# Dense stage of a graph layer: order of VectorE's first sums, three z tiles opened at the first total, and waits by PSUM bank

**Profiler page.** One profiled execution on the slowest core, in us unless ns is written; L12 is line 12 of the kernel. 1 busy time (PEld: TensorE's weight loads), 2 busy tenths in 40 slices (PEclk: granted clock), 3 DMA queues, 4 the chain that ended last, 5 costly groups with the idle time before them and its releaser, 6 DMA issues.

```text
span 872.4 us, 13894 instructions
## 1 busy us (share of the span) xinstructions
PE 646.7 (74%) x3490; PEld 501.7 (58%) x3490; DVE 709.5 (81%) x2424; ACT 477.1 (55%) x1316; POOL 713.9 (82%) x544
## 2 busy tenths in 40 slices
PE   0576786686866757668778587578519999999996
PEld 0466676675755757667677476567404555555553
DVE  5583999898989889889888587568847999999995
ACT  0545555444444454445445243244116999999996
POOL 7778888888888888888888878877659999999993
PEclk9975766767667686776655555555758999999999
DMA  7997444445444444454443434342253555555532
GB/s 238 405 409 202 92 92 83 81 86 87 87 87 86 76 68 82 86 88 87 87 86 55 83 51 87 51 69 15 11 154 121 185 184 190 177 194 178 196 116 114
DMA packets 76103, 107.44 MB, mean 123 GB/s; under 512 B 36978, under 2 KB 55938, under 8 KB 74242
## 3 DMA queue, kind: packets, MB, share of 16 engines
q1 hardware_dynamic: 40416, 95.55, 32.8%
q0 software_dynamic: 34496, 10.06, 15.6%
q10 hardware_dynamic: 1122, 1.04, 0.4%
HBM read 62.32 MB, written 44.29 MB: 122 GB/s over the span
## 4 chain that ended last, share of the span: by engine, by line
POOL 33%; PE 25%; DMA 17%; issue 13%; DVE 9%; ACT 1%; ACTq 0%; SPq 0%; POOLq 0%; DVEq 0%
POOL sums L457 25%; DMA sums<-arena 11%; POOL arena L443 8%; PE ps L1072 7%; PE ps L1063 7%; PE ps L1067 7%; DMA arena<-in_attr 3%; PE ps L1062 2%; DVE arena L717 2%; DVE ps L700 1%; DVE ps L761 1%; DMA bet<-in_beta 1%; DMA arena<-in_table,arena 1%; DVE ps L778 1%; DMA arena<-sums 1%
## 5 line engine op out<-in xcount | busy, mean ns | idle before, releaser
L457 POOL DMA_INDIRECT sums<-arena x196 | 309.8, 1580 | 69.7 <-issue 58.2
L443 POOL DMA_INDIRECT arena<-in_table,arena x196 | 194.7, 994 | 59.8 <-issue 50.3
L1014 PE MATMUL ps<-arena 128*128 128x196 bf16 x784 | 131.7, 358 | 59.0 <-ACT arena L515 58.9
L1027 PEld LDWEIGHTS ps<-arena 128*128 128x128 f32 x980 | 161.6, 252 | 14.6 <-DVE arena L807 6.4
L1027 PE MATMUL ps<-arena 128*128 128x50 f32 x980 | 155.3, 329 | 6.1 <-DVE arena L807 6.1
L1014 PEld LDWEIGHTS ps<-arena 128*128 128x128 bf16 x784 | 109.7, 144 | 72.8 <-ACT arena L515 65.2
L515 ACT ACTIVATE arena<-arena 128x512 bf16<-128x512 int32 x196 | 130.0, 716 | 27.9 <-DMA arena<-in_attr 14.8
L580 ACT ACTIVATE arena<-ps,rs 128x48 f32<-128x48 f32 x536 | 107.8, 334 | 7.2 <-DVE arena L927 6.0
L522 ACT ACTIVATE arena<-ps,arena 128x512 bf16<-128x512 f32 x49 | 33.6, 686 | 141.3 <-PE ps L972 141.3
L542 ACT ACTIVATE arena<-ps,arena 128x48 f32<-128x48 f32 x196 | 60.6, 389 | 90.3 <-issue 82.2
L717 DVE SCALAR_TENSOR_TENSOR arena<-arena 128x128 f32<-128x128 int32 x196 | 99.7, 546 | 0.0
(11 more groups left out here) (115 smaller groups left out, 1114.4 us busy)
## 6 DMA issues: line engine op xcount, KB each, us to landing
sums<-xc SPq DMA_DIRECT2D x14, 1400.0 KB, 23.8
out<-arena SPq DMA_DIRECT2D x45, 408.0 KB, 2.4
xc<-in_x SPq DMA_DIRECT2D x44, 408.0 KB, 4.5
arena<-in_src_row SPq DMA_DIRECT2D x49, 256.0 KB, 3.3
arena<-sums SPq DMA_DIRECT2D x45, 225.0 KB, 2.6
arena<-sums SPq DMA_DIRECT2D x45, 200.0 KB, 2.4
arena<-in_attr SPq DMA_DIRECT2D x49, 80.0 KB, 4.0
arena<-in_table,arena POOLq DMA_INDIRECT x196, 4.2
```

Source lines behind the costliest of these rows:

```text
L443: pool.indirect_dma_start(tg[r][:, t, :], None, table, bass.IndirectOffsetOnAxis(ap=cols[:, g:g + 1], axis=0)).then_inc(s_tg[r], 16)
L457: pool.indirect_dma_start(sums, bass.IndirectOffsetOnAxis(ap=idx[r][:, t:t + 1], axis=0), agg[q][:, t, :], None, compute_op=ALU.add).then_ ...
L1014: last = mm(p_look[g][:, b * ZW:(b + 1) * ZW], above[f % 2][:, k, t * P:(t + 1) * P], zdiff[:, k, :], start=(k == 0), stop=(k == ZK - 1))
L1027: last = mm(p_agg[:, k * S:(k + 1) * S], mk[:, o:o + P], rhs[:, t, :], start=(t == k), stop=(t == C - 1))
```

**Timings so far.**

- time, median of 3 (range): 872.72 us (870.72 to 872.73)
- the profiled execution: time, span: 874.54 us, 872.4 us
- mean granted TensorE clock: 0.743
- busy share: PE, DVE, ACT, POOL: 74%, 81%, 55%, 82%

**Task.**

```python
gate = silu(edge_attr @ W1.T + b1) @ W2.T + b2 + adapt_logit
msg  = gate * h[dst] * (cw * mj)[:, None]
agg  = segment_sum(msg, src, N) / clip(segment_sum(mj, src, N), 1e-8)[:, None]
y    = layernorm(h + agg) * gamma + beta
out  = layernorm(h + y)          # 100,000 rows of 48
```

**Modification.**

- VectorE in turn 2 takes the sum of tile 0's squares (the first tile) and its inverse deviation first, then the totals of tiles 2 and 3 (which it took in turn 1 before), then the quotient. In turn 3 the sum now goes ahead of the quotient, as in all later turns.
- TensorE, when the first total is there, opens all three z tiles at once (beta and x). Before, it opened each in the turn of its own tile.
- From the fourth tile on it opens the first bank after `s_oa` (ScalarE has read columns 0 to 9) and waits for `s_o` and `s_op` only ahead of the second bank.
- ScalarE scales columns 0 to 9 without waiting for `s_op`, signals `s_oa`, then waits for `s_op` and scales columns 10 and 11.

```diff
@@ ScalarE
                     act.wait_ge(s_rs, n - 2)
                     act.wait_ge(s_out[(f - 6) % TRING], nth(n - 6, f - 6, TRING, 16))
+                    o = outs(f - 6)
+                    if o > CA:
+                        scaled(f - 6, (f - 1) % 2, 0, CA).then_inc(s_oa, 1)
                     act.wait_ge(s_op, n - 5)
-                    if f < NST + 5:
-                        scaled(f - 6, (f - 1) % 2, 0, outs(f - 6)).then_inc(s_o, 1)
+                    if o:
+                        scaled(f - 6, (f - 1) % 2, CA if o > CA else 0, o).then_inc(s_o, 1)
@@ VectorE
-                fresh = f % 2 == 1 and on(-1)
+                fresh = f % 2 == 1 and f >= 3 and on(-1)
...
+                def inverse():
+
+                    if on(2) or on(5):
...
+                        V.reciprocal(rs[f % 2][:, a:b, :], sd[:, a:b, :]).then_inc(s_rs, 1)
-                if f in (2, 3):
-                    product()
-                    sums()
+                if f == 2:
+                    sums()
+                    inverse()
+                    total(n, f, 0, 2)
+                    invert(n, f, 0, 2)
+                    product()
                 else:
                     sums()
                     product()
-                if on(2) or on(5):
...
+                    inverse()
@@ TensorE
+            def begin(k, f):
+
+                w = f % ZRING
+                for a, b in SPLIT:
+                    if f >= ZRING and a == 0:
+                        pe.wait_ge(s_oa, k - (ZRING - 1))
+                    elif f >= ZRING:
+                        pe.wait_ge(s_o, k - (ZRING - 1))
+                        pe.wait_ge(s_op, k - (ZRING - 1))
+                        pe.sem_inc(s_pe, 1)
+                    mm(row_z(w, a, b), ones[:, :], bet_k[:, :, :].broadcast_to([BK, b - a, H]), start=True, stop=False)
+                    mm(row_z(w, a, b), identf[:, :], xc[:, bass.ds(k * CJ + a, b - a), :], start=False, stop=False)
...
-                if f - 4 >= ZRING:
-                    pe.wait_ge(s_o, k - (ZRING - 1))
-                    pe.wait_ge(s_op, k - (ZRING - 1))
-                    pe.sem_inc(s_pe, 1)
-                for a, b in SPLIT:
-                    mm(row_z(w, a, b), ones[:, :], bet_k[:, :, :].broadcast_to([BK, b - a, H]), start=True, stop=False)
-                    mm(row_z(w, a, b), identf[:, :], xc[:, bass.ds(k * CJ + a, b - a), :], start=False, stop=False)
+                if f == 4:
+                    pe.wait_ge(s_rm, 1)
+                    for g in range(ZRING):
+                        begin(g, g)
+                elif f - 4 >= ZRING:
+                    begin(k, f - 4)
```

More of the change, by code:

```diff
@@ L281, in gnn_resnorm @@
         s_vr, s_vx = sem("s_vr"), sem("s_vx")
+        s_oa = sem("s_oa")
         block = ctx.enter_context(nc.Block())
@@ L896, in product @@
                             V.tensor_copy(p_gam, gam[:, :, :]).then_inc(s_gam, 1)
-                if f in (2, 3):
+                def inverse():
+                    if on(2) or on(5):
+                        a, b = 0 if on(2) else CJ, 2 * CJ if on(5) else CJ
+                        dve.wait_ge(s_sd, n - 1)
+                        if f >= 4 and f - 4 < NST:
+                            dve.wait_ge(s_u, n - 3)
+                        if f >= 7:
+                            dve.wait_ge(s_o, n - 6)
+                            dve.wait_ge(s_op, n - 6)
+                        V.reciprocal(rs[f % 2][:, a:b, :], sd[:, a:b, :]).then_inc(s_rs, 1)
[4 more added lines that the diff above has]
+                    invert(n, f, 0, 2)
                     product()
-                    sums()
                 else:
```

**Outcome.** New time over old: 0.9897, so faster.

| | before | with the change |
|---|---|---|
| time, median (range), 4 runs each | 872.29 us (870.72 to 872.73) | 864.72 us (863.94 to 865.64) |
| ratio to before, 95% interval | | 0.9897 (0.9873 to 0.9921) |
| profiled execution: time, span | 874.54 us, 872.4 us | 863.94 us, 861.7 us |
| mean granted TensorE clock | 0.743 | 0.762 |

A forecast was written before the change was run, and what follows sets the result against it. The prediction took TensorE to bound the dense stage, busy 39.78 of 40 us, with GpSimd close behind. About 4 us from the steady part plus 4 from the start, off 872.7, gave 865 us, range 861 to 869.5.

The forecast's parts named there:

- two gains of about 4 us each: Dense stage: about 4 us from the steady part and 4 us from the start, 8 us off 872.7.
- The hole in the steady part: Dense stage, steady tiles: the hole ahead of TensorE should close, 0.1 us for each of 42 tiles, about 4 us.
- the freed wait of ScalarE: Steady part: ScalarE's first ten columns no longer wait 0.23 us for VectorE's share of the same tile.
- the release after ten columns: Steady part: TensorE gets the first ten columns' bank two columns, about 0.4 us, earlier.
- The start: First dense tiles: earlier sum, second tile's opening off the path, high clock sooner; GpSimd's order allows about 4 us.
- The second tile's opening: Start of the dense stage: its opening matmuls, 1.77 us at half clock, more with the bias, leave the path.
- the slower ending: Start: TensorE, idle after the opened tiles, runs several tiles at half clock; about 876 us; slower had chance 0.05.
- Who holds the pace now: Steady part, hole closed: GpSimd holds the pace, its 97% of 4.59 us being about 4.46 us.

**Why the prediction was right.**

The forecast was 865 us, from 872.7 less two gains of about 4 us each; the kernel took 864.72 us. Two causes of about the same size made the gain: a hole in TensorE's steady stream closed (0.11 us per tile on average, 0.2 us ahead of every second tile at its beginning), worth 4.7 us in the traces, and the dense stage started faster, worth 4.2 us. That the number fits so closely is partly luck: the traces show a gain of 8.9 us and not 8, the ratio 9.0 (6.9 to 11.1), the two medians 7.6.

- **The hole in the steady part: right, a little small.** The step was 0.1 us for each of 42 tiles, because TensorE opened a tile only when ScalarE, itself held up 0.23 us by VectorE, had read all of the old one. The pace went from 4.581 to 4.470 us per tile, 0.11 us each, 4.7 us in all. With the waits by bank alone the kernel had the full pace of 4.470 us and took 0.9951 of before, 4.3 us less; with the new start alone the pace stayed at 4.582 us and the kernel took 0.9956, 3.8 us less. So neither half hangs on the other, and together they make 8.1 of the ratio's 9.0 us.
- **Which of the two edits closes the hole.** The prediction named both the freed wait of ScalarE and the release after ten columns. The release does it alone: with ScalarE's wait for VectorE put back, the pace stayed at 4.470 us. The freed wait alone brought 4.499 us, about three quarters of the gain. In the pace nothing is added by having both: they cover the same hole. This rests on one trace of each variant.
- **The start: the size right, the reasons in the main.** Tile one's sum was to start about 2 us earlier and bring the first tile's last matmuls 1 to 2 us forward: 1.97 and 1.36 us. The second tile's opening was to leave the path, and the clock to rise sooner: in the first tile's last matmuls the granted clock is 1.00 instead of 0.50, and they take 1.61 instead of 3.06 us. No run separates these two. The start fell from 28.87 to 24.65 us. Of the 4.22 us, 0.46 belong to the waits by bank, which free the fourth tile's opening and which the forecast didn't count here: without them the start took 25.11 us.
- **The two edits of the start don't add up.** In the traces VectorE's order alone shortened the start by 2.78 us (timed: 870.20 us), the opened tiles alone by 2.47 (timed: 872.18 us), both by 3.76 (869.54 us). With the opened tiles alone TensorE had 2.47 us without work ahead of the first tile's last matmuls, which then ran at half clock. That is the slower ending that the prediction named, at the price of one set of matmuls (3.06 instead of 1.61 us) and not of several tiles. With the earlier sum the hole is 1.37 us and the clock stays high, in all four traces that have both edits. So the earlier sum seems to guard the opened tiles; no run changed the length of the hole alone.
- **Who holds the pace now: half right.** The prediction said that GpSimd would, at about 4.46 us. GpSimd is indeed busy for 40.00 of 40 us, but so is TensorE, and TensorE is the slower one: 4.470 us per tile against 4.451. TensorE still holds the pace. The two lines below are GpSimd's adds of x for the seventh and the last tile in the kernel with the change, 39 tiles apart; (839.99 - 666.42) / 39 = 4.451.

```profile
666.42 1.91 POOL L476 TENSOR_TENSOR arena<-arena,xc 128x816 f32<-128x816 f32 x1
...
839.99 1.99 POOL L476 TENSOR_TENSOR arena<-arena,xc 128x816 f32<-128x816 f32 x1
```

What stays open: the opened tiles alone showed a dense stage 2.24 us shorter in the trace, but a ratio of 0.9995 (0.9980 to 1.0010) in the timed runs. The edge stage ahead of it ended between 640.77 and 643.78 us in the traces of kernels that share it, which is as large as the effect in question. Two tiles in the middle of the kernel with the change take 4.62 and 4.54 us where all others of the steady part take 4.46 to 4.47; the first of them is the first tile after the hardware loop of the dense stage jumps back (turn 22 of the kernel). Whether the jump is the cause was not tried.

**What to carry to other kernels.**

Where a saturated engine refills a buffer that another engine reads in pieces, signal each PSUM bank as its last reader leaves it, not the buffer: here an earlier release by about 0.4 us was worth 0.11 us per tile, all that the hole had. The Trainium skill, PSUM — Partial Sum Buffer, section "PSUM bank collisions raise a hardware error", asks to guard PSUM by bank and calls accesses of two engines to different banks clean; the trace agrees, with TensorE's matmul into the first bank starting at 724.83 us while ScalarE reads the second until 724.96. At the start of a pipeline look for work of the later, saturated engine that needs nothing yet, but look at the hole behind it and the clock after it: here the same early work was followed by half clock after 2.47 us without work, and by full clock after 1.37 us.

**What the runs showed of the hardware.**

With the opened tiles alone TensorE had worked at the high level of its clock (granted clock 1.00) until about 653.2 us and then had 2.47 us without work; the next four matmuls ran at the low level (0.50) and took 3.06 us, twice the 1.53 of the steady part. In the kernel with the change three holes in a row, of 1.37, 1.00 and 1.46 us, left the matmuls behind them at 1.61 us and a granted clock of 1.00. The three other traces with both edits of the start have the hole of 1.37 us too, and 1.61 us behind it.

TensorE's matmul into one PSUM bank began at 724.83 us while ScalarE was still reading the other bank of the same tile, until 724.96, and the pace with this overlap was 4.470 us per tile instead of 4.581.
